# The stages ahead of two selective scans, written as one program over chunks

**Profile.** The page is one execution under the profiler, slowest core; times in us unless marked ns, Lnnn a source line. Parts: engine busy times, 40 slices in busy tenths (PEclk is TensorE's granted clock), DMA queues, the critical chain, the costliest instruction groups (busy, mean ns, idle before and its releaser), DMA issues. The chain is left out here.

```text
span 3135.7 us, 42464 instructions
## 1 busy us (share of the span) xinstructions
PE 2167.7 (69%) x15025; PEld 1456.0 (46%) x15028; DVE 2122.7 (68%) x5400; ACT 1114.4 (36%) x2309; POOL 855.9 (27%) x616
## 2 busy tenths in 40 slices
PE   5676777766585789746666478878885765466657
PEld 3455555555462677512135256457773551111134
DVE  4999999999744656548854856844443353999931
ACT  2343334333332244332310255523332343333324
POOL 2123221221141200023500021073320131798900
PEclk9788888888686899966678689989995896688978
DMA  4111111111100054300000032000002000000000
GB/s 164 58 54 68 58 54 64 54 68 57 52 2 29 30 197 170 123 0 0 0 1 9 0 118 90 17 1 1 1 1 69 28 29 0 0 0 0 0 1 14
DMA packets 41658, 131.98 MB, mean 42 GB/s; under 512 B 4336, under 2 KB 10608, under 8 KB 35568
## 3 DMA queue, kind: packets, MB, share of 16 engines
q1 hardware_dynamic: 41456, 129.36, 11.2%
HBM read 82.16 MB, written 47.19 MB: 41 GB/s over the span
## 5 line engine op out<-in xcount | busy, mean ns | idle before, releaser
L2779 POOL TENSOR_TENSOR sub_drive<-sub_delta_u,xn_tok 128x512 f32<-128x512 f32 x192 | 358.8, 1896 | 126.7 <-ACT xn_tok L2760 96.6
L2748 PE MATMUL banks<-sub_state_out,ident 128*128 128x512 f32 x384 | 278.6, 821 | 150.4 <-DVE sub_state_out L2799 149.2
L2789 DVE TENSOR_TENSOR_SCAN sub_state<-sub_decay,sub_drive 128x512 f32<-128x512 f32 x192 | 327.0, 1705 | 43.6 <-ACT sub_decay L2768 43.6
L984 DVE MATCH_REPLACE8 sub_topk_work<-sub_topk_best,sub_topk_work 128x256 f32<-128x256 f32 x896 | 356.1, 408 | 0.0
L977 DVE MAX8 sub_topk_best<-sub_topk_work 128x8 f32<-128x256 f32 x896 | 312.4, 410 | 0.0
L1030 POOL TENSOR_TENSOR sub_probs<-sub_probs,sub_topk_work 128x1024 f32<-128x1024 f32 x32 | 75.5, 2360 | 583.0 <-ACT sub_topk_work L605 583.0
L2748 PEld LDWEIGHTS banks<-sub_state_out,ident 128*128 128x128 f32 x384 | 75.8, 239 | 325.4 <-DVE sub_state_out L2799 323.5
L482 PE MATMUL banks<-fold,sub_own_out 128*128 128x64 f32 x64 | 21.8, 443 | 211.0 <-DVE sub_own_out L655 211.0
L863 PE MATMUL banks<-ctx_feat,weights 128*128 128x256 f32 x512 | 149.1, 445 | 10.9 <-ACT weights L904 10.9
L2768 ACT ACTIVATE sub_decay<-sub_delta,sub_neg_a 128x504 f32 x192 | 129.3, 711 | 62.9 <-DVE sub_state L2789 62.9
L870 PE MATMUL banks<-weights,ctx_feat 128*128 128x512 f32 x256 | 131.7, 641 | 11.3 <-ACT weights L904 11.3
(11 more groups left out here) (556 smaller groups left out, 5259.3 us busy)
## 6 DMA issues: line engine op xcount, KB each, us to landing
kv<-weights SPq DMA_DIRECT2D x144, 256.0 KB, 2.0
sub_kv_pairs<-kv SPq DMA_DIRECT2D x32, 1024.0 KB, 6.4
kv<-weights SPq DMA_DIRECT2D x16, 512.0 KB, 2.6
sub_kv_pairs<-kv SPq DMA_DIRECT2D x16, 512.0 KB, 3.7
ctx_feat<-in_ctxT SPq DMA_DIRECT2D x1, 4096.0 KB, 16.1
sub_kv_pairs<-kv SPq DMA_DIRECT2D x16, 256.0 KB, 4.0
sub_ctx_rows<-in_ctx SPq DMA_DIRECT2D x1, 4096.0 KB, 15.6
weights<-in_w SPq DMA_DIRECT2D x1, 3771.0 KB, 20.6
```

The costliest lines, as they stand in the source:

```text
L984: step(nc.vector.match_replace(work[:, g % 2, i, :], best[:, i, :], src[:, i, :], NEG))
L2748: nc.tensor.matmul(k.banks[:, c, :], k.ident[:, :], part[:, i % NP, :], start=(n == 0), stop=(n == STATES - 1)).then_inc(k.sem("parts_used ...
L2779: nc.gpsimd.tensor_tensor(drive[:, i % ND, :], du[:, c, cols], brow[:, n % (AHEAD + 1), :], ALU.mult).then_inc(k.sem("drive_ready"), 1)
L2789: nc.vector.tensor_tensor_scan(state[:, i % NS, :], decay[:, i % NB, :], drive[:, i % ND, :], 0.0, ALU.mult, ALU.add).then_inc(k.sem("scan ...
```

**Timings so far.**

| what | us |
|---|---|
| median of 3 runs (lowest to highest) | 3140.84 (3138.51 to 3142.34) |
| the profiled execution's own time | 3137.83 |
| its span in the trace | 3135.7 |
| TensorE busy (PE), share of the span | 2167.7 (69%) |
| VectorE busy (DVE) | 2122.7 (68%) |
| ScalarE busy (ACT) | 1114.4 (36%) |
| GpSimd busy (POOL) | 855.9 (27%) |
| mean granted TensorE clock | 0.828 of full speed |

**Computes.**

```python
# second scan (the first is the same with 2 taps, rank 64, and y * silu(z) after it)
xv = x @ W_in                                  # 256 -> 512
xv = silu(causal_depthwise_conv(xv, conv_w) + conv_b)
ssm = xv @ W_x                                 # 512 -> 16 + 16 + 16
dt_raw, Bp, Cp = split(ssm, [16, 32])
delta = softplus(dt_raw @ W_dt + b_dt)
A = -exp(A_log)
h[t] = exp(delta[t] * A) * h[t-1] + delta[t] * xv[t] * Bp[t]   # 16 states a feature
y = sum_n(h * Cp) + xv * D
return y @ W_out
```

**Modification.** All stages of an opening become one block, with a program for each engine. The tiles that pass to the scan are set up by a small class. The convolution goes by pairs of chunks and starts when a chunk's projection is in SBUF; the low-rank products go chunk by chunk as SiLU delivers, and accumulate in four PSUM banks of their own. ScalarE reads each bank of the product for delta twice, once for delta itself and once for its absolute value; before, the absolute value was a pass over SBUF. The rounded term of softplus lies in the tile for delta times u. The set-up (the exponential of A, the zeroing of the decay tile, the three-way bfloat16 split of B and C, delta times u) moves from a block of its own into the same programs.

```diff
...
+DECAYS = 4
...
-def short_conv(k, items):
...
+class ScanInputs:
+    def __init__(self, k, ctx, chunks):
+        rows = 2 * STATES
+        self.chunks, self.rows = chunks, rows
+        self.u, self.delta, self.du = (k.sb(ctx, n, [P, chunks, TOKENS]) for n in ("u", "delta", "delta_u"))
+        self.bc = k.sb(ctx, "bc", [3 * rows, TOKENS])
+        self.split = k.sb(ctx, "bc_split", [3 * rows, TOKENS], BF16)
+        self.pick = k.sb(ctx, "row_pick", [3 * rows, rows], BF16)
+        self.neg_a = k.sb(ctx, "neg_a", [P, chunks, STATES])
+        self.decay = k.sb(ctx, "decay", [P, DECAYS, BANK])
+def scan_opening(k, a, w, gate=None):
+    chunks, rows = a.chunks, a.rows
+    halves = TOKENS // BANK
+    ntaps = w["taps"].shape[2]
+    low_rank = w["wdt_low"].shape[2]
+    u, delta, du = a.u, a.delta, a.du
+    raws = [(w["win"], c * P, u[:, c, h * BANK:(h + 1) * BANK], ACT.Identity, h) for c in range(chunks) for h in range(halves)]
+    if gate is not None:
+        raws += [(w["win"], D + c * P, gate[:, c, h * BANK:(h + 1) * BANK], ACT.Silu, h) for c in range(CHUNKS) for h in range(halves)]
+    steps = [(c, h) for c in range(chunks) for h in range(halves)]
+    def taps_before(c):
+        return 2 * ntaps * (c // 2) + 2 * (ntaps - 1) + c % 2
+    with ExitStack() as room:
+        e = k.sb(room, "softplus_e", [P, chunks, TOKENS])
+        dt = k.sb(room, "dt_low", [low_rank, TOKENS])
+        picks = k.sb(room, "row_picks", [3 * rows, rows])
+        with nc.Block() as block:
+            @block.tensor
+            def _(pe):
+                def ring(n):
+                    if n >= 4:
+                        pe.wait_ge(k.sem("ring_used"), n - 3)
+                    return k.banks[:, n % 4, :]
+                for n, (weight, f, _, _, h) in enumerate(raws):
+                    bank = ring(n)
+                    for i in range(CHUNKS):
+                        last = nc.tensor.matmul(bank, weight[:, i, f:f + P], k.xnT[:, i, h * BANK:(h + 1) * BANK], start=(i == 0), stop=(i == CHUNKS - 1))
+                    last.then_inc(k.sem("ring_ready"), 1)
+                for c in range(chunks):
+                    pe.wait_ge(k.sem("u_ready"), c + 1)
+                    for weight, m, base in ((w["wdt_low"], low_rank, 4), (w["wbc"], 3 * rows, 6)):
+                        for h in range(halves):
+                            last = nc.tensor.matmul(k.banks[0:m, base + h, :], weight[:, c, 0:m], u[:, c, h * BANK:(h + 1) * BANK],
+                                                    start=(c == 0), stop=(c == chunks - 1))
+                            if c == chunks - 1:
+                                last.then_inc(k.sem("low_in_psum"), 1)
+                for m, (c, h) in enumerate(steps):
+                    if m < halves:
+                        pe.wait_ge(k.sem("dt_ready"), h + 1)
+                    nc.tensor.matmul(ring(len(raws) + m), w["wdt"][:, 0, c * P:(c + 1) * P], dt[:, h * BANK:(h + 1) * BANK], start=True,
+                                     stop=True).then_inc(k.sem("ring_ready"), 1)
+            @block.scalar
+            def _(act):
+                nc.scalar.activation(a.neg_a[:, :, :], w["a_log"], ACT.Exp).then_inc(k.sem("a_ready"), 1)
+                for n, (_, _, out, func, _) in enumerate(raws):
+                    act.wait_ge(k.sem("ring_ready"), n + 1)
+                    nc.scalar.activation(out, k.banks[:, n % 4, :], func).then_inc(k.sem("ring_used"), 1)
+                for c in range(chunks):
+                    act.wait_ge(k.sem("taps_done"), taps_before(c) + 1)
+                    nc.scalar.activation(u[:, c, :], delta[:, c, :], ACT.Silu).then_inc(k.sem("u_ready"), 1)
+                for h in range(halves):
+                    act.wait_ge(k.sem("low_in_psum"), h + 1)
+                    nc.scalar.copy(dt[:, h * BANK:(h + 1) * BANK], k.banks[0:low_rank, 4 + h, :]).then_inc(k.sem("dt_ready"), 1)
+                for h in range(halves):
+                    act.wait_ge(k.sem("low_in_psum"), halves + h + 1)
+                    nc.scalar.copy(a.bc[:, h * BANK:(h + 1) * BANK], k.banks[0:3 * rows, 6 + h, :]).then_inc(k.sem("bc_ready"), 1)
+                act.wait_ge(k.sem("u_ready"), chunks)
+                for m, (c, h) in enumerate(steps):
+                    n = len(raws) + m
+                    cols = slice(h * BANK, (h + 1) * BANK)
+                    act.wait_ge(k.sem("ring_ready"), n + 1)
+                    nc.scalar.activation(delta[:, c, cols], k.banks[:, n % 4, :], ACT.Identity, bias=w["dtb"][:, c:c + 1])
+                    nc.scalar.activation(e[:, c, cols], k.banks[:, n % 4, :], ACT.Abs, bias=w["dtb"][:, c:c + 1]).then_inc(k.sem("ring_used"), 1)
+                for c in range(chunks):
+                    act.wait_ge(k.sem("ring_used"), len(raws) + halves * (c + 1))
+                    nc.scalar.activation(e[:, c, :], e[:, c, :], ACT.Exp, scale=-1.0).then_inc(k.sem("exp_ready"), 1)
+                for c in range(chunks):
+                    act.wait_ge(k.sem("low_ready"), c + 1)
+                    nc.scalar.activation(e[:, c, :], e[:, c, :], ACT.Ln, bias=1.0).then_inc(k.sem("log_ready"), 1)
+            @block.gpsimd
+            def _(pool):
+                nc.gpsimd.memset(a.decay[:, :, :], 0.0)
+                for c in range(chunks):
+                    pool.wait_ge(k.sem("rounded_ready"), c + 1)
+                    nc.gpsimd.tensor_tensor(du[:, c, :], e[:, c, :], du[:, c, :], ALU.subtract).then_inc(k.sem("low_ready"), 1)
+            @block.vector
+            def _(dve):
+                link = linker(dve, k.sem("dve_step"))
+                every = slice(0, 3 * rows)
+                link(nc.vector.tensor_tensor(picks[:, :], k.ident[every, 0:rows], k.ident[every, rows:2 * rows], ALU.add))
+                nc.vector.tensor_tensor(a.pick[:, :], picks[:, :], k.ident[every, 2 * rows:3 * rows], ALU.add)
+                dve.wait_ge(k.sem("a_ready"), 1)
+                nc.vector.tensor_scalar(a.neg_a[:, :, :], a.neg_a[:, :, :], -1.0, None, ALU.mult)
+                for first in range(0, chunks, 2):
+                    for j in range(ntaps):
+                        for c in (first, first + 1):
+                            tap = w["taps"][:, c, ntaps - 1 - j:ntaps - j]
+                            o = delta[:, c, :].rearrange("p (b s) -> p b s", s=SEQ)
+                            v = u[:, c, :].rearrange("p (b s) -> p b s", s=SEQ)
+                            if j == 0:
+                                dve.wait_ge(k.sem("ring_used"), halves * (c + 1))
+                                nc.vector.tensor_scalar(delta[:, c, :], u[:, c, :], tap, w["cbias"][:, c:c + 1], ALU.mult, ALU.add
+                                                        ).then_inc(k.sem("taps_done"), 1)
+                            else:
+                                dve.wait_ge(k.sem("taps_done"), 2 * ntaps * (first // 2) + 2 * (j - 1) + c % 2 + 1)
+                                nc.vector.scalar_tensor_tensor(o[:, :, j:], v[:, :, :SEQ - j], tap, o[:, :, j:], ALU.mult, ALU.add
+                                                               ).then_inc(k.sem("taps_done"), 1)
+                dve.wait_ge(k.sem("bc_ready"), halves)
+                link(nc.vector.tensor_copy(a.split[:, :], a.bc[:, :]))
+                for first in (1, 2):
+                    for i in range(first, 3):
+                        at = slice(rows * i, rows * (i + 1))
+                        link(nc.vector.tensor_tensor(a.bc[at, :], a.bc[at, :], a.split[at, :], ALU.subtract))
+                        link(nc.vector.tensor_copy(a.split[at, :], a.bc[at, :]))
+                for c in range(chunks):
+                    dve.wait_ge(k.sem("exp_ready"), c + 1)
+                    nc.vector.tensor_scalar(du[:, c, :], e[:, c, :], 1.0, 1.0, ALU.add, ALU.subtract).then_inc(k.sem("rounded_ready"), 1)
+                for c in range(chunks):
+                    dve.wait_ge(k.sem("log_ready"), c + 1)
+                    link(nc.vector.tensor_tensor(du[:, c, :], du[:, c, :], e[:, c, :], ALU.add))
+                    link(nc.vector.scalar_tensor_tensor(delta[:, c, :], delta[:, c, :], 0.0, du[:, c, :], ALU.max, ALU.add))
+                    nc.vector.tensor_tensor(du[:, c, :], delta[:, c, :], u[:, c, :], ALU.mult)
+        k.clear()
...
-def selective_scan(k, ctx, chunks, u, delta, bc, a_log, skip, y):
+def selective_scan(k, ctx, a, skip):
...
-            nc.scalar.activation(neg_a[:, :, :], a_log, ACT.Exp).then_inc(k.sem("a_ready"), 1)
...
-            nc.gpsimd.memset(decay[:, :, :], 0.0)
...
-            nc.vector.tensor_tensor(du[:, :, :], delta, u, ALU.mult)
...
-            link(nc.vector.tensor_copy(split[:, :], bc[:, :]))
...
-        u = k.sb(ctx, "u", [P, chunks, TOKENS])
-        delta = k.sb(ctx, "delta", [P, chunks, TOKENS])
-        dt = k.sb(ctx, "dt_low", [STATES, 1, TOKENS])
-        bc = k.sb(ctx, "bc", [6 * STATES, TOKENS])
```

(56 more changed lines are left out.)

**Forecast.** Only the order of stages was taken to bound the openings. Savings of 27 to 30 us (second) and 16 to 17 us (first), less table reloads, gave about 43 us net: 3098 us, 8 in 10 within 3090 to 3108.

**Outcome.** The edit saved 1.7% of the run time.

The changed kernel takes 3089.88 us (median of 4 runs, 3086.22 to 3090.91) against 3141.02 us before (4 runs, 3138.51 to 3142.34): a ratio of 0.9829, 95% interval 0.9812 to 0.9845, or 51.1 us less.

The account below looks back on a forecast made before the run.

Parts of the forecast that it names:

- order bounds the two openings: Both openings, 65.5 and 106.9 us: stages run one after another, each engine waiting; VectorE idles 16.08, TensorE 19.93 in the second.
- the first opening, and the end of both: First opening: Exp's load 9 to 10 us earlier; in each opening about 7 us saved before the scan.
- The first opening as a whole: First opening: convolution hides under the gate's projection, Exp's load comes earlier and set-up goes, together 16 to 17 us.
- TensorE's idle gap there: First opening: with convolution under the gate's projection, TensorE's idle gap falls from 6.9 us to about 2.
- the second opening up to Exp's load: Second opening: Exp's table load moves from 2653.11 to about 2630 to 2633, 20 to 23 us earlier.
- stays near 13 us: Second opening: the product for delta keeps its length, its 16 matmuls having taken 0.82 us each, paced by TensorE.
- 6 to 9 had been allowed: Second opening: the low-rank products' 16.56 us shrink behind SiLU to about 6 to 9 us.
- the convolution's last tap: Second opening: VectorE starts the first chunk pair under the projection; last tap at about 2607.5 instead of 2615.2.
- the reload of Exp's table in the scan: Scan rounds: with Ln last before the scan's Exp, a table load costs at most 1.28 us in each of four rounds.
- the way to the other side: Later matmul stages: TensorE's granted clock (0.828) shifts by 2.5%, about 54 us, giving 3152 us; chance of slower 0.02.

Follow-up runs that it names:

- the run with 11.16 us: Changed kernel with overlap removed, product for delta waiting for B and C, separate absolute-value pass and set-up block restored, only block ends kept away: 3132.47 us, ratio 0.9959.

**Why the prediction had the right direction and too small a gain.**

**The main cause.** The kernel gained 51.1 us (3141.02 to 3089.88) because stages that had run one after another now run under each other; VectorE and ScalarE have as much to do as before (2122.7 and 2126.4 us busy, 1114.4 and 1118.5). Of the 50.5 us that the two openings lost in the traces, putting back the waits for a whole stage (convolution behind the whole projection, low-rank products behind all of SiLU) returned 22.7; 3.0 of these came through TensorE's clock, which fell in the waits and slowed the low-rank products. Putting the scan's set-up back into a block of its own returned 15.7, of which 1.5 were a slower projection that the edit does not touch. With these two, the pass for absolute values and a wait for B and C all put back, and only the fewer block ends kept, the openings were 7.4 us shorter than before: 3.0 us by a higher clock in three products, 4.4 by the block ends. The difference, 50.5 - 22.7 - 14.2 - 7.4, is 6.2 us; the separate pass for absolute values (3.9 and 0.4 us) and the wait for B and C (0.7 us in each opening) come to 5.7, read in one trace and not run alone. So the parts add up within a microsecond.

**Right: order bounds the two openings.** The forecast read the idle times ahead of the stages as the cost. They went: TensorE waited 3.06 us instead of 19.93 for the first low-rank product in the second opening, and the kernel followed. With the overlap alone taken out again it waited 18.75 us, and the two openings were 22.7 us longer.

**Right: the first opening, and the end of both.** Exp's table load was to come 9 to 10 us earlier in the first opening, and came 10.1 us earlier. About 7 us were to go between that load and the scan in each opening; 7.2 and 6.7 us went. The first opening as a whole was put at 16 to 17 us and gave 17.3. This fit is in part luck: the forecast names TensorE's idle gap there, 6.9 to about 2 us (it fell to 1.63), but not that the low-rank products behind the gap would run at a higher clock, which gave 2.4 us (9.97 to 7.57).

**Too small: the second opening up to Exp's load.** It was to come 20 to 23 us earlier and came 26.5 us earlier; the opening was put at 27 to 30 us and gave 33.2. The step that failed is the sentence that the product for delta "stays near 13 us": it took 10.44. The 13.13 us had been taken from the rows as a property of these matmuls; it was one of their clock. Before, they ran at the upper clock for 0.9 us and then at the lower one for 12.24 us; after the change, for 3.6 us at the upper and 6.83 at the lower. In the other runs the product took 11.16 us where the clock fell after 2.9 us, 10.43 where it fell after 3.7, 10.28 after 3.8, and 9.09 after 4.9. The end of the long wait is not what shortened the product: with the overlap taken out, TensorE idled 18.75 us ahead of the low-rank products, and the product for delta still took 10.43 us. Before the change a block end, with 1.28 us of idle TensorE, stood right ahead of the product, and in the run with 11.16 us a gap of 0.67; whether that is the reason stays open.

That step is 2.6 of the 4.9 us by which Exp's load came earlier than the middle of the forecast. The rest is small: the low-rank products left 6.9 us behind SiLU where 6 to 9 had been allowed (they gained 1.7 us by their clock, 16.56 to 14.90), the convolution's last tap came half a microsecond earlier, and SiLU's last chunk and the reading of the last bank took about 1 us less than the forecast leaves for them.

What idle time does to the clock was measured by keeping TensorE busy with spare matmuls in a kernel whose overlap had been taken out: the two openings were 4.2 us shorter for it, with the low-rank products at 14.90 instead of 16.28 us, and the product for delta at 9.09 instead of 10.43. The page "TensorE: Matmul & The Clock Gate" of the Trainium skill, in "Part 1: The HAM clock gate", has it that an idle TensorE drops to half its clock; the traces agree, with 0.62 granted over an idle wait of 18.7 us and 1.00 over the same wait filled with matmuls. What no reading of idle time explains is that the product for delta, with 16 rows of weights, lost the clock while TensorE was working, even behind a stretch of 47.55 us with matmuls in 45.97 of them (0.74 granted over its own stretch).

**About right: the reload of Exp's table in the scan.** At most 1.28 us in each of four rounds, part of it hidden, had been set against the gain: the two openings were to give 43 to 47 us, and the net was put at 43, about 2 below the middle. The load is there in all four rounds (1.28 us each), but ScalarE starts it at once at the head of the round and only its end sticks out: in the second scan the first copy began 1.05 us after the first matmul where it was 0.65 before (2636.84 - 2635.79 against 2690.47 - 2689.82), in its second round 1.02 against 0.64; in the first scan 1.06 and 0.86 against 0.64. So it costs 0.2 to 0.4 us a round, 1.4 us in all. "ScalarE: Activation LUTs" of the Trainium skill, in the section "What ACT_TABLE_LOAD costs", adds about 1.4 us of draining to a load of 1.28 us; the trace has Exp's first instruction 1.29 us after the start of the load (2605.75 to 2607.04), and the measurement decides.

**Not seen: the way to the other side.** A lower TensorE clock in the rest of the kernel was named as the risk. The mean granted clock was 0.828 before and 0.835 after. Outside the openings the profiled spans differ by 0.8 us (51.3 - 50.5), less than the runs of one kernel do among themselves (3086.22 to 3090.91 us).

The forecast thus stood on the right mechanism, with one wrong duration in its sum. Of the 8.1 us by which the gain exceeded 43, 4.7 lie in the second opening, most of them in the product for delta, 0.8 in the first, and 0.6 in the table loads. The other 2.0 lie outside the openings and the loads; no row places them, and the runs of one kernel scatter by more. Without them the time would lie within the 3090 to 3108 us of the forecast.

**What to carry to other kernels.**

When a stretch is a row of short stages with one busy engine in each, its price is the sum of the stages, and the gain from chunk-wise handing on can be added up from the timeline: for each stage, when its first chunk is ready, and which engine is then the last. Ask of each bare stage whether its inputs were ready earlier: the split of B and C and the exponential of A depended on nothing late, and moving them, with delta times u, into other stages was worth 14 of 51 us. A duration of TensorE from the old trace holds only with the clock that it had there; if the change closes the idle gap ahead of it, take the duration of the same matmuls at the other clock as the bound, and then ask which engine is the slower one. Here two matmuls took 0.86 us at the upper clock, but ScalarE, which now reads each bank twice, began a new bank every 1.14 us (2596.36, 2597.50), so a product for delta all at the upper clock would not have come down to 16 times 0.43 us.

**What the runs showed of the hardware that had not been expected.**

TensorE's clock was lost in two ways: by idle time ahead of a stage (granted 0.60 to 0.62 over waits of 18.7 and 19.3 us), and during the product for delta itself, whose matmuls use 16 rows: after the change the stretch behind 2598.0 us has 6.43 us of PE busy in 7.70 us at a granted 0.50. The low-rank products of the second opening, with 16 and 96 columns of weights in turn but 128 rows, kept 1.00 over 14.8 us. That the few rows are the reason is not shown. The product for delta of the first opening, with 64 rows, kept 1.00, but it lasts 3.70 us, about as long as the one with 16 rows kept its clock (3.6 us); no run changed the rows alone.

In a kernel whose overlap had been taken out, spare matmuls with no use, in a bank that is overwritten later, made the two openings 4.2 us shorter.
